# Projections of a cross-attention kernel: operands loaded columns first, the normalisation folded into the query weights, keys and values ahead of the queries

### What does this kernel compute?

```python
x  = x + xattn(layernorm(x), ctx)
# in xattn, 16 heads of 32:
q  = layernorm(x) @ Wq + bq
kv = ctx @ Wkv + bkv                 # keys and values
q  = q / sqrt(32)
q, k = fq_sym(q, axis=-1), fq_sym(k, axis=-1)   # one scale for each token and head
v  = fq_sym(v, axis=tokens)                     # one scale for each channel, over all tokens
attn = fq_unsigned(softmax(q @ k.T))
out  = (attn @ v) @ Wp + bp
# fq_sym: s = max|x| / 127; clip(round(x / s), -127, 127) * s
x  = x + ffn(layernorm(x))
```

### Which lines change?

- Two more inputs are given, `x` and `ctx` with features as rows and tokens as columns, laid out before the launch. They are loaded in groups of four tiles (1 MB) as operands of the products; the fp32 transposes and ScalarE's two copies per tile are gone. The rows of x are still loaded for the moments.
- The normalisation of x is no longer applied to it: the column mean of Wq, made by four products with a matrix of ones, is taken from Wq by GpSimd, and the reciprocal deviation scales each row of q together with the bias.
- All k and v products come first, then all q products. k, v and q have two PSUM banks each.
- The first residual of k is subtracted by GpSimd instead of VectorE.
- The largest value of v is taken over four tiles at a time instead of two. Its scale is made between the first q tiles; GpSimd then divides v tile by tile and VectorE rounds it four tiles at a time between the last q tiles.
- Weights are loaded by chunks on two queues, each chunk with its own semaphore. The loops are unrolled.

```diff
-                    for c in range(DC):
-                        last = nc.tensor.transpose(ps_ctxT[:, c * P:(c + 1) * P], ctx_in[:, p, c * P:(c + 1) * P], ident[:, :])
-                    for c in range(DC):
-                        last = nc.tensor.transpose(ps_xT[:, c * P:(c + 1) * P], x_in[:, p, c * P:(c + 1) * P], ident[:, :])
...
+                for n in range(NT):
+                    token_columns(n // QUAD, n)
+                    wait(pe, s_kf, n - 1)
+                    product(ps_k[p], n // QUAD, n, Wkv, 0, s_k_ps, s_wk)
+                    wait(pe, s_vf, n - 1)
+                    product(ps_v[p], n // QUAD, n, Wkv, D, s_v_ps, s_wv)
+                    if n == 2:
+                        for c in range(DC):
+                            last = nc.tensor.matmul(ps_m[:, :], ones[:, :], Wq[:, c, :], start=(c == 0), stop=(c == DC - 1))
...
+                for n in range(NT):
+                    if n == 3:
+                            last = nc.tensor.transpose(ps_m[:, c * P:(c + 1) * P], vmax[:, c * P:(c + 1) * P], ident[:, :])
+                    if n == 5:
+                            last = nc.tensor.matmul(ps_r[:, c * P:(c + 1) * P], ones[:, :], vdiag[:, c, :], start=True, stop=True)
+                    wait(pe, s_qf, n - 1)
+                    product(ps_q[n % 2], G, n, Wq, 0, s_q_ps)
...
 # GpSimd
+                for n in range(NT):
+                    nc.gpsimd.tensor_tensor(kf[:, p, :, :], kf[:, p, :, :], krep[:, p, :, 0, :], ALU.subtract).then_inc(s_krest, 1)
+                    if QUAD <= n < QUAD + DC:
+                        nc.gpsimd.tensor_tensor(Wq[:, c, :], Wq[:, c, :], wmean, ALU.subtract).then_inc(s_wc, 1)
...
+                for n in range(NT):
+                    nc.gpsimd.tensor_tensor(Vf[:, n, :], Vf[:, n, :], row[:, :], ALU.mult).then_inc(s_vdiv, 1)
...
 # VectorE
-                nc.vector.tensor_tensor(Vf[:, :, :], Vf[:, :, :], ps_xT[:, :].unsqueeze(1).broadcast_to([P, NT, D]),
-                                        ALU.mult).then_inc(s_vdiv, 1)
-                nc.vector.tensor_scalar(vint[:, :, :], Vf[:, :, :], ROUND, -ROUND, ALU.add, ALU.add).then_inc(s_vint, 1)
+                for n in range(NT):
+                    keys(n)
+                v_biased(NT - 1)
+                v_largest(NQ - 1)
+                k_low(NT - 1)
...
+                for n in range(NT):
+                    q_scaled(n)
+                    if n > 0:
+                        q_divided(n - 1)
+                    q_scale(n)
+                    if n > 0:
+                        q_rounded(n - 1)
+                    q_recip(n)
+                    if n == 3:
+                        v_scales()
+                    if n in (9, 11, 13, 14):
+                        v_rounded((9, 11, 13, 14).index(n))
```

More of the change, by code:

```diff
@@ L71, in carry, with projections @@
     eng.sem_inc(passed, 1)
-def projections(nc, x2, c2, A_Wq, A_bq, A_Wkv, A_bkv, keep):
+def projections(nc, x2, xT_d, cT_d, A_Wq, A_bq, A_Wkv, A_bkv, keep):
     k3T, vint, vscale, vout, qint, stats, ident, identb, qrep = keep
+    QUAD = 4
+    NQ = NT // QUAD
     ctx = ExitStack()
@@ L103, in projections @@
         krecip = sb("krecip", [P, H], FP32)
-        qmax = sb("qmax", [P, H], FP32)
-        qscale = sb("qscale", [P, H], FP32)
-        qrecip = sb("qrecip", [P, H], FP32)
+        qmax = sb("qmax", [P, 2, H], FP32)
         vm4 = sb("vm4", [P, DC], FP32)
         vr4 = sb("vr4", [P, DC], FP32)
-        vdiag = sb("vdiag", [P, DC, P], FP32)
         ones = sb("ones", [P, P], FP32)
[L111 to L116, removed]
+        vdiag = kf[:, 0, :, :].rearrange("p h d -> p (h d)").rearrange("p (c t) -> p c t", c=DC)
+        wmean = qf[:, 0, :, :].rearrange("p h d -> p (h d)")
+        row = bk
+        ps_k = [pb(f"ps_k{i}") for i in range(2)]
+        ps_v = [pb(f"ps_v{i}") for i in range(2)]
+        ps_q = [pb(f"ps_q{i}") for i in range(2)]
+        ps_m, ps_r = pb("ps_m"), pb("ps_r")
+        s_wk = [sem(f"wk_in{c}") for c in range(DC)]
+        s_wv = [sem(f"wv_in{c}") for c in range(DC)]
+        s_wq, s_first = sem("wq_in"), sem("first_columns_in")
+        s_bk, s_bv, s_bqin = sem("bk_in"), sem("bv_in"), sem("bq_in")
+        s_cols = [sem(f"columns_in{i}") for i in range(2)]
         s_x = [sem(f"x_in{i}") for i in range(2)]
-        s_ctxT_ps, s_xT_ps = sem("ctxT_in_psum"), sem("xT_in_psum")
-        s_ctxT, s_xT = sem("ctxT_ready"), sem("xT_ready")
         s_k_ps, s_v_ps, s_q_ps = sem("k_in_psum"), sem("v_in_psum"), sem("q_in_psum")
-        s_bn, s_mv, s_rstd, s_xn = sem("bn_done"), sem("mean_var"), sem("rstd_done"), sem("x_normalised")
-        s_var, s_std = sem("variance_eps"), sem("std_done")
+        s_bn, s_mv, s_var, s_std, s_rstd = (sem("bn_done"), sem("mean_var"), sem("variance_eps"), sem("std_done"),
+                                            sem("rstd_done"))
         s_kf, s_kmax, s_kscale, s_krecip = sem("k_biased"), sem("k_max"), sem("k_scale"), sem("k_recip")
@@ L142, in _, with load_columns, load_rows @@
             def _(sp):
[L144 to L148, removed]
+                def load_columns(G):
+                    g = G % NQ
+                    if 2 <= G <= NQ + 1:
+                        sp.wait_ge(s_v_ps, QUAD * (G - 1))
+                    if G > NQ + 1:
+                        sp.wait_ge(s_q_ps, QUAD * (G - 1 - NQ))
+                    sp.dma_start(cols[:, G % 2, :, :], columns[G // NQ][:, :, g * QUAD * P:(g + 1) * QUAD * P]).then_inc(s_cols[G % 2], 16)
+                def load_rows(n):
+                    wait(sp, s_bn, n - 1)
+                    sp.dma_start(x_in[:, n % 2, :], x2[n * P:(n + 1) * P, :]).then_inc(s_x[n % 2], 16)
                 def k_transposes(n):
@@ L155, in k_transposes @@
                     sp.dma_start_transpose(k3T[:, :, n * P:(n + 1) * P], krep[:, p, :, :, :].rearrange("t h a d -> t (h a d)")).then_inc(s_k3T[p], 16)
+                sp.dma_start(cols[:, 0, :, 0:P], columns[0][:, :, 0:P]).then_inc(s_first, 16)
+                for c in (1, 3):
+                    load_weights(sp, c, 0, s_wk[c])
+                for c in (1, 3):
+                    load_weights(sp, c, 1, s_wv[c])
+                sp.dma_start(cols[:, 0, :, P:QUAD * P], columns[0][:, :, P:QUAD * P]).then_inc(s_cols[0], 16)
+                load_rows(0)
+                load_rows(1)
+                load_columns(1)
+                sp.dma_start(Wq[:, :, :], A_Wq.rearrange("(c p) n -> p c n", p=P)).then_inc(s_wq, 16)
                 for n in range(NT):
-                    p = n % 2
+                    if n % QUAD == 0 and n > 0:
+                        load_columns(n // QUAD + 1)
                     if n + 2 < NT:
[L160 to L163, removed]
+                        load_rows(n + 2)
                     if n > 0:
                         k_transposes(n - 1)
+                load_columns(NQ + 1)
                 k_transposes(NT - 1)
+                for G in range(NQ + 2, 2 * NQ):
+                    load_columns(G)
                 for p in range(2):
-                    sp.wait_ge(s_ctx[p], 16 * (NT // 2))
-                    sp.wait_ge(s_x[p], 16 * (NT // 2))
                     sp.wait_ge(s_k3T[p], 16 * (NT // 2))
@@ L189, in _ @@
             def _(act):
[L191 to L196, removed]
+                for c in (0, 2):
+                    load_weights(act, c, 0, s_wk[c])
@@ L198, in k_parts @@
+                act.dma_start(bk[:, :], A_bkv[0:D].partition_broadcast(P)).then_inc(s_bk, 16)
+                for c in (0, 2):
+                    load_weights(act, c, 1, s_wv[c])
+                act.dma_start(bv[:, :], A_bkv[D:2 * D].partition_broadcast(P)).then_inc(s_bv, 16)
+                act.dma_start(bq[:, :], A_bq.partition_broadcast(P)).then_inc(s_bqin, 16)
+                for n in range(NT):
+                    p = n % 2
                     act.wait_ge(s_kval, n + 1)
                     wait(act, s_k3T[p], 16 * (n // 2))
-                    nc.scalar.copy(krep[:, p, :, 0, :], kf[:, :, :]).then_inc(s_khi, 1)
+                    nc.scalar.copy(krep[:, p, :, 0, :], kf[:, p, :, :]).then_inc(s_khi, 1)
@@ L218, in _ @@
-                for n in range(NT):
-                    body(n // 2, n, n % 2)
-                k_parts(NT - 1, 1)
+                    nc.scalar.copy(krep[:, p, :, 1, :], kf[:, p, :, :]).then_inc(s_kmid, 1)
+                    if n == QUAD - 1:
+                        act.wait_ge(s_wm_ps, 1)
+                        nc.scalar.activation(wmean, ps_m[:, :], ACT.Copy, scale=1.0 / D).then_inc(s_wm, 1)
+                act.wait_ge(s_var, 1)
+                nc.scalar.activation(std[:, :], mv[:, :, 1], ACT.Sqrt).then_inc(s_std, 1)
@@ L222, in _ @@
+                act.wait_ge(s_vrow, 1)
+                act.wait_ge(s_kf, NT)
+                nc.scalar.copy(row[:, :], ps_r[:, :]).then_inc(s_row, 1)
             @block.tensor
             def _(pe):
[L224 to L230, removed]
-                    for c in range(DC):
```

(189 more changed lines are left out.)

157 lines of the change are left out of this document (43 added, 114 removed).

### What does the profiler show before the change?

One profiled execution on the slowest core, in us unless ns is written; L12 is line 12 of the kernel. 1 busy time (PEld: TensorE's weight loads), 2 busy tenths in 40 slices (PEclk: granted clock), 3 DMA queues, 4 the chain that ended last, 5 costly groups with the idle time before them and its releaser, 6 DMA issues. The chain is left out here.

```text
span 1361.7 us, 20359 instructions
## 1 busy us (share of the span) xinstructions
PE 1076.6 (79%) x6971; PEld 442.3 (32%) x6988; DVE 1100.4 (81%) x2017; ACT 877.1 (64%) x1493; POOL 552.6 (41%) x393
## 2 busy tenths in 40 slices
PE   4999992777787778877877768788777875499997
PEld 2444441123332233332322323233233332244443
DVE  2888887888988988889898898888988883567766
ACT  0222220787777777777777767677777773588886
POOL 0000000554845649456484582746558455000000
PEclk9999996557566565655656656565675655699999
DMA  4433321899998999999999999999999995800001
GB/s 162 93 93 91 87 54 36 183 186 191 181 190 166 181 174 184 188 180 181 178 174 187 185 173 169 166 183 187 172 193 178 176 194 101 315 1 32 32 1 62
DMA packets 593423, 199.43 MB, mean 146 GB/s; under 512 B 569264, under 2 KB 575408, under 8 KB 593328
## 3 DMA queue, kind: packets, MB, share of 16 engines
q1 hardware_dynamic: 584432, 172.27, 68.2%
q0 software_dynamic: 7936, 23.08, 6.1%
q10 hardware_dynamic: 960, 2.88, 0.6%
HBM read 40.89 MB, written 14.68 MB: 41 GB/s over the span
## 5 line engine op out<-in xcount | busy, mean ns | idle before, releaser
L785 ACT ACTIVATE prob<-scores,bias,stats 128x1024 uint16<-128x1024 f32 (+2 forms) x512 | 611.8, 1199 | 221.7 <-DVE bias L735 219.7
L622 PE MATMUL scores<-k3T,q3T 96*128 96x512 bf16 x1024 | 469.0, 570 | 197.6 <-ACT prob L785 191.7
L724 DVE TENSOR_REDUCE least<-scores 128x1 f32<-128x1024 f32 (+1 forms) x256 | 291.4, 1138 | 6.8 <-PE scores L622 3.9
L731 DVE TENSOR_REDUCE least<-scores 128x1 f32<-128x512 f32 x256 | 176.4, 689 | 91.6 <-PE scores L622 89.4
L622 PEld LDWEIGHTS scores<-k3T,q3T 96*128 96x128 bf16 x1024 | 83.1, 113 | 478.9 <-ACT prob L785 433.1
L721 DVE TENSOR_REDUCE least<-scores 128x1 f32<-128x512 f32 (+1 forms) x256 | 193.9, 757 | 9.6 <-PE scores L622 8.4
L582 PE MATMUL misc<-probT,vint 128*32 128x128 f16 x4096 | 131.9, 309 | 7.0 <-DMA probT<-prob 6.2
L582 PEld LDWEIGHTS misc<-probT,vint 128*32 128x32 f16 x4096 | 98.4, 138 | 108.1 <-issue 97.6
L539 POOL TENSOR_SCALAR w_sig<-w_in 128x768 f32<-128x768 f32 x32 | 88.9, 2778 | 106.1 <-DMA x_scratch<-x 60.8
L735 DVE CUSTOM_DVE_ANT_0 moved<-least,stats 128x3 f32<-128x3 f32 x256 | 114.5, 447 | 9.0
L785 ACT ACTIVATION_READ_ACCUMULATOR prob<-scores,bias,stats 128x1 f32 x512 | 99.5, 194 | 0.0
(11 more groups left out here) (110 smaller groups left out, 1335.2 us busy)
## 6 DMA issues: line engine op xcount, KB each, us to landing
w_in<-in_L_ffn_w_gating_dram POOLq DMA_DIRECT2D x32, 256.0 KB, 5.7
ctx_in<-in_ctx_dram SPq DMA_DIRECT2D x16, 256.0 KB, 2.7
x_in<-in_x_dram SPq DMA_DIRECT2D x16, 256.0 KB, 2.9
xres<-in_x_dram SPq DMA_DIRECT2D x16, 256.0 KB, 3.6
w_in<-in_L_ffn_w_linear_dram POOLq DMA_DIRECT2D x32, 128.0 KB, 5.8
probT<-prob SPq DMA_TRANSPOSE x256, 4.6
wg_scratch<-w_out POOLq DMA_DIRECT2D x32, 128.0 KB, 2.3
x_scratch<-x POOLq DMA_DIRECT2D x16, 256.0 KB, 4.4
```

Source lines behind the costliest of these rows:

```text
L622: nc.tensor.matmul(banks(T, u, 1), q3T[0:PARTS * HD, h, :], k3T[0:PARTS * HD, h, u * BANK:(u + 1) * BANK], start=True, stop=True).then_inc ...
L724: nc.vector.tensor_reduce(least[:, T % 2, 1:2], banks(T, n, 3 - n), axis=AX_X, op=ALU.max, negate=True).then_inc(s_least, 1)
L731: nc.vector.tensor_reduce(least[:, T % 2, 2:3], banks(T, 3, 1), axis=AX_X, op=ALU.max, negate=True).then_inc(s_least, 1)
L785: nc.scalar.activation(prob[:, T % PBUF, u * BANK:(u + n) * BANK], banks(T, u, n), ACT.Exp, bias=bias[:, T % PBUF:T % PBUF + 1], scale=sta ...
```

### How long did it take before?

| | before |
|---|---|
| time, median of 3 runs | 1356.87 us (1356.59 to 1371.6) |
| profiled execution, its own time | 1363.51 us |
| its span | 1361.7 us, mean granted TensorE clock 0.706 |
| busy over the span | PE 1076.6 us (79%), DVE 1100.4 us (81%), ACT 877.1 us (64%), POOL 552.6 us (41%) |
| first 212 us (products of the projections) | granted clock 1.00 |
| 212 to 238 us (values rounded) | PE busy 4.25 us, DVE busy 21.67 us, granted clock 0.51 |

### What was predicted before the run?

The prediction took TensorE to bound the kernel ahead of attention. Gains of 58 us (transposes 20, tail 23, start 15) minus 12 us of costs gave about 46 us less, so 1311 us, range 1298 to 1326.

### What happened to the run time?

Run time went down by 3.2%.

| | before | after |
|---|---|---|
| time, median | 1358.73 us (1356.59 to 1371.6, 4 runs) | 1317.88 us (1314.74 to 1319.73, 4 runs) |
| ratio to before, 95% interval | | 0.9678 (0.9613 to 0.9743) |
| profiled execution, its own time; span | 1363.51 us; 1361.7 us | 1314.74 us; 1312.6 us |
| first product of the projections starts | 21.07 us | 4.98 us |
| last product of the projections ends | 208.58 us | 184.53 us |

The kernel became 3.2% faster, by the ratio of the runs taken together. In this pair of profiles the first stage is 45.4 us shorter, seen at three edges: 16.1 us at the first product (21.07 - 4.98), 8.0 us between first and last product (187.5 against 179.55), 21.3 us from the end of the last product to attention (27.3 against 6.0).

The account below looks back on a forecast made before the run.

Parts of the forecast that it names:

- The start: First product waits for one tile of columns and a quarter of the key weights: about 6 us instead of 21, 15 less.
- The transposes: Ahead of attention, the two sets of transposes on TensorE go: 20 us less.
- The tail: Between last product and attention, v rounding moves beside the q products; about 4 us remain, some 23 of 27 go.
- Against it: Added costs ahead of attention: mean of Wq, v transposes and scale spread, a stall, and coupling; 12 us together.
- The mean of Wq: Added work ahead of attention, one product's worth: 3.6 us more.
- The transposes and the spread of the scales of v: The v transposes and spread of the scales, now among the q products: some 3 us more.
- the third q product: Stall between the last v and this product while VectorE finishes keys, v maximum and deviations: about 3 us more.
- the 3 us for VectorE and TensorE coupling in the key tiles: Per key tile VectorE needs about 6.7 us against TensorE's 7.2, and the two couple: 3 us more allowed.
- The way it could have gone wrong: VectorE waits break TensorE's q stream, clock falls to 0.51, q products take twice 57.5 us: about 1365 us; no separate chance.

### Why was the prediction right?

**The main cause.** The projections were a chain on TensorE with a late start and a long VectorE tail, and the change cut all three parts: the first product comes at 5.0 us instead of 21.1 (16.1 us), the stretch from the first to the end of the last product takes 179.6 us instead of 187.5 (8.0 us), and 6.0 us instead of 27.3 pass between the last product and attention (21.3 us). The sum is 45.4 us of a stage of 235.9 us; the prediction had 46.

**The start, forecast 15 us, measured 16.1.** The first product was to wait for one tile of columns and a quarter of the key weights only, and did. Loading the weights whole again brought back 5.6 us at the first product and 4.3 us at the start of attention. The other 10.5 us are read from the trace before and not tried apart: there TensorE stood 14.1 us behind biases, moments and normalisation, which are off its path now that the columns are loaded and the normalisation is folded into the query weights.

**The transposes, forecast 20 us.** About right for the old kernel, by its timeline:

```profile
68.25 0.60 PE L240 MATMUL ps_ctxT<-ident,ctx_in 128*128 128x128 f32 x4
68.69 0.60 PE L245 MATMUL ps_xT<-ident,x_in 128*128 128x128 f32 x4
69.53 3.70 PE L253 MATMUL ps_k<-Wkv,ctxT 128*128 128x512 f32 x8 [0.24 <-ACT ctxT L211]
```

The next tile's first product starts at 81.21 us. So tiles followed each other every 11.7 us, of which three products take 10.3; over 16 tiles the rest is about 22 us, 14 for the two sets (0.44 us each) and 8 for the wait for ScalarE's copies of them. The sum of busy times, 20.2 us, came near this by luck: it counts 0.60 us and more for a set that holds the next instruction up by 0.44, and leaves out the wait. In the new kernel the sets would cost less: with 32 unused ones added back, without copies, attention started only 8.1 us later, 7.2 of it in the key tiles.

**The tail, forecast 23 us, measured 21.3.** The forecast left 4 us behind the last product, one q tile's work on VectorE; it was 6.0, because VectorE is behind TensorE when the last product ends. With the division and rounding of v put back at the end, attention started 11.0 us later, 1.7 of them from a stretch at the lower clock. The making of the scale of v, which took 7.4 us behind the last tile before (214.6 to 222.0 us) and now lies between the first q tiles, is most of the rest; it was not put back alone.

**Against it, forecast 12 us.** The stretch of the products became 8.0 us shorter, so with about 21 us of transposes and their waits gone (the first tile's stood ahead of it), about 13 us came in. The size was right, the items partly. The mean of Wq took 3.4 us (forecast 3.6). The transposes and the spread of the scales of v took 2.7 us, 1.2 of them a wait (forecast 3). TensorE stood 2.28 us for the third q product (forecast 3). But the 3 us for VectorE and TensorE coupling in the key tiles did not come: TensorE never waited there; its tiles follow each other every 6.87 us, and a key tile of VectorE that was catching up took 5.1 us, and 1.1 more with its share of the v maximum. The prediction had added up the durations of VectorE's rows at 0.69 us, while back to back independent passes start 0.60 us apart.

**What the prediction did not see.** Two losses of together about 3 us came instead, so the sum was met by luck here. The first tile lost 3.1 us against the later ones, where the old kernel's first tile lost 1.7 (the first product took 6.54 us, against 5.44 before). And TensorE waited for VectorE three more times in the q tiles, 1.85 us together: while GpSimd divided v, VectorE's division of q took 1.41 us instead of 0.68 and the scale 1.23 instead of 0.17, and a q tile took 4.4 us instead of under 3.43. With GpSimd's divisions left out VectorE's division, scale and rounding of q were 9.0 us shorter together, TensorE's last product ended 2.5 us sooner and attention started 3.4 us earlier. The step that failed is the one that took durations on VectorE from rows in which GpSimd stood still: before the change GpSimd did nothing between 34 and 212 us but one copy of 1.5 us, and the forecast has no term for what GpSimd's new work does to VectorE. The Trainium skill says in "SBUF — State Buffer", section "Who interferes with whom", that a VectorE instruction with two inputs in SBUF, or one of the forms such as tensor_scalar in a two-port mode, contends with a GpSimd instruction that reads SBUF, and that tensor_reduce does not. By that rule, the trace agrees: the division and the scale stretched, the reduction of q stayed at 0.69 us, and the bias of q, which reads its large input from PSUM, at 0.75 us. The rounding of q, a tensor_scalar too, was stretched only once (1.46 us at 144.94 us) and took 0.41 to 0.43 us otherwise.

**The way it could have gone wrong**, a fall of the granted clock over the q products, did not come: the clock was 1.00 in every stretch up to 184 us, though TensorE waited 2.28 us once. It can come: with the values put last the same wait was followed by one product at the lower clock, which cost 1.7 us.

**The total.** The median was 1317.88 us for a forecast of 1311, with the stage forecast within 1 us. The difference is in the rest and in the base: before had a median of 1358.73 us here where the prediction started from 1356.87 (1.9 of the 6.9 us), and the medians lie 40.9 us apart where the stage became 45.4 us shorter in the profiles. What the unchanged code behind the projections took differed from profile to profile, between 1114.8 and 1125.8 us over the seven kernels' profiles, with no pattern that follows the edits; why is open.

### What carries over to other kernels?

Read a stage by its three edges: when the bounding engine starts, how it is paced, and what stands between its last instruction and the next stage. Here 37 of 45 us came from the first and the last, where the engine called the bound was idle. Work that is moved to another engine beside the bound one should be priced by what it does to its neighbours too: 22.7 us of GpSimd work replaced 8.7 us on VectorE, and added 9.0 us to VectorE's other instructions. So VectorE had no less to do; what paid was the place, since those 9.0 us fell where TensorE hid most of them and cost 3.4, while the 8.7 us had stood in the tail whole. Whether VectorE's own division between the q tiles would have done as well was not tried. And a cost found by adding it back holds only for the kernel it is added to: 32 sets of transposes, 14 us of TensorE's time, cost 8 us in the changed kernel and 12 us in the same kernel without GpSimd's divisions, depending on whether TensorE had waits that they could fill.

### What did the runs show of the hardware?

- GpSimd's tensor_tensor on two SBUF operands (1.45 us) running at the same time doubled VectorE's tensor_tensor on SBUF (0.68 to 1.41 us) and stretched a tensor_scalar of 16 elements a partition from 0.17 to 1.23 us. The short instruction suffered most for its size. GpSimd's 16 divisions varied too, from 1.25 to 1.71 us; its subtraction of the same shape took 1.16 us in the key tiles. There VectorE's scale of k, 0.16 us otherwise, took 0.84 us in three tiles while GpSimd took the mean from Wq.
- The largest |v| over four tiles took 3.69 us (2048 elements a partition into 512), over two tiles 1.23 us (1024 into 512, before the change). Twice the elements took three times as long, so with the two-input maximum of 0.69 us behind each, four tiles cost 4.38 us in one piece and 3.84 us in two. This was not tried apart.
- The same wait of TensorE, 2.28 us in the changed kernel and 2.30 us with the values last, left the clock at 1.00 in the one and was followed by a product of 5.40 instead of 3.70 us in the other, in a stretch of mean granted clock 0.83. With the weights whole and with GpSimd's division left out the wait was 2.29 us and the clock stayed at 1.00:

```profile
130.00:140.00 10.00, 9.24 (x25) 4.41 (x26) 8.55 (x19) 0.00 (x0) 1.46 (x1) 1.00 0.33 59
```

```profile
130.00:140.00 10.00, 9.10 (x20) 4.13 (x21) 7.00 (x16) 0.00 (x0) 1.46 (x1) 0.83 0.27 52
```

  The first row is of the changed kernel, the second of the run with the values last.
- The first fp32 product took 6.54 us in the changed kernel, and 5.44 both with the weights whole and before the change, where later ones take 3.60, though the granted clock of these stretches reads 1.00. Why is open.
- A run whose only edit made its first stage 4.3 us longer had the shortest profile of all, 1309.6 us. Steps of that size are read from the edges of a stage, not from the total.
